# Latent attention: one VectorE instruction per block for scale, mask and row maximum, and both blocks normalised by GpSimd

## The diff under test

On VectorE, the scaling-and-masking instruction over 384 columns and the two row-maximum reductions become two fused instructions, one per block, that read PSUM, add the mask, multiply by the negative scale, write the negated scores and leave their row minimum (the negated maximum). ScalarE's exponential takes scale -1 to match. The multiplication of the first block by its inverse denominator goes from VectorE to GpSimd, ahead of that of the second block, and one semaphore for both blocks is left where there were two.

```diff
                 def transposes(u):
-                    pe.wait_ge(S["scaled_1st"], u + 1)
                     pe.wait_ge(S["scaled"], u + 1)
...
                 def exp(u):
-                    act.wait_ge(S["maxed"], u + 1)
+                    act.wait_ge(S["biased"], u + 1)
                     for i, (lo, hi) in enumerate(((0, P), (P, W))):
                         ins = nc.scalar.activation(sc[:, u % RING, lo:hi], sc[:, u % RING, lo:hi], ACT.Exp,
-                                                   bias=nmax[:, u % RING, i:i + 1],
+                                                   bias=nmax[:, u % RING, i:i + 1], scale=-1.0,
                                                    accum_out=den[:, u % RING, i:i + 1])
...
                 def normalise(u):   # GpSimd
                     pool.wait_ge(S["rden"], u + 1)
                     pool.wait_ge(S["q_add"], min(KU + u + 4, KU + UNITS))
-                    p = sc[:, u % RING, P:W]
-                    nc.gpsimd.tensor_scalar(p, p, den[:, u % RING, 1:2], None, ALU.mult).then_inc(
-                        S["scaled"], 1)
+                    for i, (lo, hi) in enumerate(((0, P), (P, W))):
+                        p = sc[:, u % RING, lo:hi]
+                        ins = nc.gpsimd.tensor_scalar(p, p, den[:, u % RING, i:i + 1], None, ALU.mult)
+                    ins.then_inc(S["scaled"], 1)
...
                     # VectorE, bias_and_max(u)
-                    nc.vector.scalar_tensor_tensor(out=s, in0=bank[2 + u % 2][:, 0:W], scalar=SCALE, in1=mask[:],
-                                                   op0=ALU.mult, op1=ALU.add).then_inc(S["biased"], 1)
-                    dve.wait_ge(S["biased"], u + 1)
                     for i, (lo, hi) in enumerate(((0, P), (P, W))):
-                        ins = nc.vector.tensor_reduce(nmax[:, u % RING, i:i + 1], s[:, lo:hi], AX, ALU.max,
-                                                      negate=True)
-                    ins.then_inc(S["maxed"], 1)
+                        ins = nc.vector.tensor_tensor_reduce(
+                            out=s[:, lo:hi], in0=bank[2 + u % 2][:, lo:hi], in1=mask[:, lo:hi], scale=-SCALE,
+                            scalar=3.0e38, op0=ALU.add, op1=ALU.min, accum_out=nmax[:, u % RING, i:i + 1])
+                    ins.then_inc(S["biased"], 1)

                 def normalise(u):   # VectorE
                     dve.wait_ge(S["exped"], u + 1)
                     nc.vector.reciprocal(den[:, u % RING, :], den[:, u % RING, :]).then_inc(S["rden"], 1)
-                    dve.wait_ge(S["rden"], u + 1)
-                    p = sc[:, u % RING, 0:P]
-                    nc.vector.tensor_scalar(p, p, den[:, u % RING, 0:1], None, ALU.mult).then_inc(
-                        S["scaled_1st"], 1)
```

More of the change, by code:

```diff
@@ L1890, in latent_attention @@
                 "q_rot", "q_add", "s_mm",
-                "biased", "maxed", "exped", "rden", "scaled", "scaled_1st", "p_tr",
+                "biased", "exped", "rden", "scaled", "p_tr",
                 "p_copied", "pv", "o_copied", "y_mm", "y")}
```

## What the kernel has to compute

```python
q_lat = jnp.einsum('bhsd,hdr->bhsr', q_nope, wuk)
scores = jnp.einsum('bhsr,btr->bhst', q_lat, c_kv) + jnp.einsum('bhsd,btd->bhst', q_rope, k_rope[:, 0])
scores = scores / jnp.sqrt(jnp.float32(DN + DR))
causal = jnp.tril(jnp.ones((s, s), dtype=bool))
scores = jnp.where(causal, scores, jnp.finfo(scores.dtype).min)
probs = jax.nn.softmax(scores, axis=-1)
out_lat = jnp.einsum('bhst,btr->bhsr', probs, c_kv)
out = jnp.einsum('bhsr,hdr->bhsd', out_lat, wuv)
...
return out.transpose(0, 2, 1, 3).reshape(b, s, H * DV) @ w_out
```

## The kernel as it stood

| what | before |
|---|---|
| time, median of 3 runs (lowest to highest) | 2962.61 us (2961.04 to 2963.91) |
| profiled execution: span on the chip | 2961.0 us |
| profiled execution's own time | not listed apart from the three runs |
| TensorE matmul busy over the span | 2409.1 us (81%) |
| VectorE / ScalarE / GpSimd busy over the span | 1892.9 / 1044.5 / 1022.9 us |
| scores tile: first and last masking instruction start | 2058.9 and 2534.1 us |

### Its profile

The page is one execution under the profiler, slowest core; times in us unless marked ns, Lnnn a source line. Parts: engine busy times, 40 slices in busy tenths (PEclk is TensorE's granted clock), DMA queues, the critical chain, the costliest instruction groups (busy, mean ns, idle before and its releaser), DMA issues. The chain is left out here.

```text
span 2961.0 us, 37345 instructions
## 1 busy us (share of the span) xinstructions
PE 2409.1 (81%) x13136; PEld 1679.3 (57%) x13136; DVE 1892.9 (64%) x3690; ACT 1044.5 (35%) x2713; POOL 1022.9 (35%) x734
## 2 busy tenths in 40 slices
PE   5888988898968947778713687676999999799998
PEld 5777777687756722222202465354666666477776
DVE  2656656655663279999997655444888888632223
ACT  2444444344434263333320301331555555511112
POOL 3423332422103115555543100102444444255553
PEclk8999999998988956766656788768999999899999
DMA  2100010100003000000000100032000000122221
GB/s 75 37 33 18 22 36 15 36 22 29 1 16 132 1 13 1 0 0 0 0 6 6 52 3 2 20 142 87 1 1 1 1 1 1 46 87 91 89 86 61
DMA packets 20269, 94.28 MB, mean 32 GB/s; under 512 B 3202, under 2 KB 4226, under 8 KB 15666
## 3 DMA queue, kind: packets, MB, share of 16 engines
q1 hardware_dynamic: 20084, 91.90, 9.1%
HBM read 89.79 MB, written 2.10 MB: 31 GB/s over the span
## 5 line engine op out<-in xcount | busy, mean ns | idle before, releaser
L1139 DVE TENSOR_TENSOR_SCAN ssm_state<-ssm_decay,ssm_drive 128x512 f32<-128x512 f32 x128 | 287.7, 2248 | 0.0
L1069 POOL TENSOR_TENSOR ssm_read_out<-ssm_state,ssm_b_and_c 128x512 f32<-128x512 f32 x128 | 208.1, 1626 | 201.6 <-DVE ssm_state L1139 201.6
L1008 PE MATMUL bank<-ssm_read_out,ident 128*128 128x512 f32 x256 | 204.7, 918 | 74.5 <-POOL ssm_read_out L1069 74.4
L589 ACT ACTIVATE gqa_scores<-gqa_scores,gqa_neg_max 128x128 f32<-128x128 f32 (+1 forms) x256 | 114.6, 448 | 395.9 <-DVE gqa_neg_max L687 395.9
L1008 PEld LDWEIGHTS bank<-ssm_read_out,ident 128*128 128x128 f32 x256 | 59.3, 270 | 218.7 <-POOL ssm_read_out L1069 186.9
L2070 POOL TENSOR_TENSOR mla_queries_t<-mla_queries_t,mla_rotated 64x256 f32<-64x256 f32 x128 | 92.9, 726 | 247.2 <-DVE mla_rotated L2114 247.2
L697 DVE TENSOR_SCALAR gqa_scores<-gqa_scores,gqa_denominators 128x128 f32<-128x128 f32 (+1 forms) x256 | 174.9, 726 | 4.6
L2230 POOL TENSOR_TENSOR moe_w_lo<-moe_weights,moe_w_hi 128x1536 fp32r<-128x1536 f32 x40 | 139.8, 3496 | 107.1 <-DVE moe_w_hi L2364 107.1
L1050 ACT ACTIVATE ssm_decay<-ssm_dt,ssm_a 128x512 f32<-128x512 f32 x128 | 92.2, 722 | 230.1 <-DVE ssm_state L1139 230.1
L706 DVE TENSOR_TENSOR gqa_out_t_lo<-bank,gqa_out_t_hi 128x256 fp32r<-128x256 f32 x128 | 54.2, 423 | 172.8 <-ACT gqa_out_t_hi L605 172.3
L259 PE MATMUL bank<-ident,norm_normed 128*128 128x128 f32 x256 | 55.5, 393 | 120.3 <-ACT norm_normed L234 119.8
(11 more groups left out here) (382 smaller groups left out, 7202.0 us busy)
## 6 DMA issues: line engine op xcount, KB each, us to landing
moe_weights<-in_w SPq DMA_DIRECT2D x40, 768.0 KB, 4.3
gqa_weights<-in_Wqkv SPq DMA_DIRECT2D x8, 1536.0 KB, 6.6
gqa_weights<-in_Wo SPq DMA_DIRECT2D x8, 1024.0 KB, 4.7
mla_w_out<-in_w_out SPq DMA_DIRECT2D x8, 1024.0 KB, 6.4
mix_w_qkv<-in_Wqkv SPq DMA_DIRECT2D x3, 1024.0 KB, 4.8
mla_w_q_up_t<-in_w_q_up_nope_t SPq DMA_DIRECT2D x2, 1536.0 KB, 9.0
ffn_down_int<-in_down SPq DMA_DIRECT2D x11, 256.0 KB, 2.7
ffn_gate_int<-in_gate SPq DMA_DIRECT2D x4, 688.0 KB, 5.8
```

The lines of the kernel that those rows point to most:

```text
L589: ins = nc.scalar.activation(sc[:, u % 3, lo:hi], sc[:, u % 3, lo:hi], ACT.Exp, bias=nmax[:, u % 3, i:i + 1], accum_out=den[:, u % 3, i:i ...
L1008: nc.tensor.matmul(bank[c][:], ident[:], hc[:, u % RING, :], start=(n == 0), stop=(n == STATES - 1)).then_inc(S["y_mm"], 1)
L1069: nc.gpsimd.tensor_tensor(hc[:, u % RING, :], hs[:, u % RING, :], bc[:, (u // KC) % RING, 1, :], ALU.mult).then_inc(S["read"], 1)
L1139: nc.vector.tensor_tensor_scan(hs[:, v % RING, :], da[:, v % RING, :], dbx[:, v % RING, :], 0.0, ALU.mult, ALU.add).then_inc(S["scan"], 1)
```

## Timing with the edit

New time over old: 0.9982, so close to no change.

| what | before | after |
|---|---|---|
| time, median of 20 runs (lowest to highest) | 2961.43 us (2957.38 to 2966.73) | 2955.65 us (2952.66 to 2961.75) |
| ratio after / before, 95% interval | | 0.9982 (0.9976 to 0.9989) |
| profiled execution: span | 2961.0 us | 2950.9 us |
| VectorE / GpSimd busy over the span | 1892.9 / 1022.9 us | 1741.3 / 1097.4 us |
| changed stage, first to last scores matmul (L1952) | 475.59 us | 470.46 us |

The kernel is faster by 0.18%, 5.3 us by the ratio: small, but its interval leaves out 1. The two profiled spans differ by more, 10.1 us. The stage holds 5.1 us of that; 2.6 us lie ahead of it and 2.4 us behind it, where nothing was changed, and are the difference of two single executions.

A forecast was written before the change was run, and what follows sets the result against it. TensorE was taken to bound the changed stage; with no matmul removed, only 1 to 2 us of its waits and of fill and drain could be won, giving 2961.0 us, range 2955.5 to 2965.5 us.

The forecast's parts named there:

- That TensorE sets the pace: Changed stage: TensorE was taken as the limiting engine, 199.39 us busy in 200 us at full granted clock.
- The sign that carried this: Changed stage, 480 us: TensorE waits only 3.4 us for ScalarE and 2.8 for GpSimd; VectorE waits 32.7 for TensorE's scores.
- That VectorE would fall to about 2.3 us a pass and GpSimd stay at 2.2 to 2.6: Changed stage: VectorE falls from 3.3 us; GpSimd gains at most 0.93 on 1.64 us, under the 3.74 us pass.
- That none of it is on TensorE's path: Changed stage: probabilities are transposed three passes after their scores, so even half a microsecond more in normalising is covered.
- That 1 to 2 us can be won: Changed stage: the gain counted from TensorE's waits, 6.2 us in all, and a little at fill and drain.
- the fill: Start of the changed stage: with the drain, a little to be won beside TensorE's waits, within 1 to 2 us.
- That the slow side would need fused instructions far slower than their parts: VectorE, changed stage: two fused instructions taking 3 us cost 110 us more, 3070 us; slower by over 0.2%: chance 0.07.
- The 4.6 us a pass named for it: VectorE's pass in the changed stage if the two fused instructions took 3 us, over 128 units.
- The range: Whole kernel: forecast time between 2955.5 and 2965.5 us, around 2961.0 us.
- the likeliest class: Whole kernel: time within 0.2% of before, chance 0.84; faster by over 0.2% had 0.09, slower 0.07.

## Review

### Why the prediction was right, and what it mis-sized

The main cause of the outcome: the change takes 1.2 us a pass from VectorE's busy time (3.35 to 2.15 us), and VectorE was last on only a handful of the 128 passes of this stage. The stage's gain of 5.13 us lies in seven passes at its start (3.83 us) and in two at turns of the batch, where the output of a finished sequence is copied out (0.65 us each); the other 117 full passes took 3.77 us before and after. The kernel went from 2961.43 to 2955.65 us, ratio 0.9982 (0.9976 to 0.9989).

- **That TensorE sets the pace: right.** With four matmuls taken out of each pass, the changed kernel's pass fell from 3.77 to 2.95 us; with VectorE's time put back instead, the steady pass stayed at 3.77 us. The sign that carried this was the waits: TensorE waited 6.2 us in 480 us, VectorE 32.7 us for TensorE.
- **That VectorE would fall to about 2.3 us a pass and GpSimd stay at 2.2 to 2.6: right.** 2.15 and 2.24 us. The two fused instructions take 292 and 419 ns and 83 ns for each maximum read out, and from masking to rotation the queue advances in 0.67 us where it took 1.23.
- **That none of it is on TensorE's path: right for the steady passes, wrong for the start and the turns.** While the pipeline fills, TensorE's passes lack their later parts and VectorE's 3.47 us a pass is the longer one; at a turn the copy and statistics of the finished output, 1.5 us more on VectorE, come on top of a queue with 0.3 us a pass to spare. The first turn cost nothing before either: there the first of the two copies has no statistics ahead of it, 0.9 us less work on VectorE. With four matmuls out of each pass, when every turn cost, the first took 0.8 us less than the others.
- **That 1 to 2 us can be won: this is the term that was mis-sized.** The prediction put TensorE's waits of 6.2 us down to ScalarE (3.4) and GpSimd (2.8), and gave no working for counting only 1 to 2 us of them as won. They fell to 0.9 us. Both engines had been waiting for VectorE: ScalarE's copy stood in its queue behind an exponential that, in one of those passes, waited 1.38 us for VectorE's maximum, and GpSimd's rotation, in another, 1.63 us for VectorE's part of it. The sum of the waits was a good measure, and the likeliest value should have stood close to it; the fill, which the prediction counted on top, held 4.7 of the 6.2 us.
- **That the slow side would need fused instructions far slower than their parts: it did not happen.** They took 0.71 us together against 3 us in that case. The 4.6 us a pass named for it leaves in the maximum over the narrow block, 0.29 us in the trace before; with that taken off too it would have been 4.4 us.
- **The range held, by a hair:** 2955.65 us against a lower end of 2955.5. By the forecast point, 2961.0 us, beside the 2962.61 us then known, the gain was named at 1.6 us; it was 5.3 us by the ratio. That the time came out inside owes something to luck, and so does the likeliest class, within 0.2%: the ratio's interval reaches to 0.24% faster.

Which half did it? Either: with the fused instruction alone the kernel took 0.9984 of the time before (0.9975 to 0.9993), with the move to GpSimd alone 0.9983 (0.9975 to 0.9992). Each half alone brought the pass at the turns to 3.77 us and passes 4 to 7 from 15.70 us to 12.83 and 12.91; both together brought 12.32. Once VectorE was no longer last, taking more from it brought little, 0.5 to 0.6 us in those passes. The move alone helped by 0.17%: GpSimd had time to spare (87.57 of 200 us busy before). With VectorE time put back as idle work (183.26 of 200 us busy, 177.54 in the kernel before), the turns cost 4.45 us again and the kernel took 0.9997 (0.9988 to 1.0006) of the time before. The turns show the cause plainly; in the first passes of that run a slower GpSimd (its rotation took 1.34 us for 0.72) and a granted clock that fell to half (0.50) during a wait of 1.72 us came on top of what VectorE cost.

What stays open: passes 1 to 3 took 7.1 to 7.5 us in the profiles of before, after and the move alone and 8.8 us in those of the kernels with the fused instruction alone and with VectorE's time put back, where the granted clock was 0.50 for longer (7.5 us and more, against less than 5), after a stretch in which TensorE was busy only 0.7 of 2.5 us in all of them; whether the kernels or the single executions differ there wasn't tried.

### What to carry to other kernels

A change that relieves an engine which isn't last in the steady state can still pay where the pipeline fills (3.8 us here) and where extra work comes due (1.3 us at two turns), and the waits of the engine that sets the pace, added up, measure what it can bring: 6.2 us here, beside 5.3 us won. They may not be a strict bound: with VectorE's time put back, TensorE's clock fell to half during a wait of 1.72 us and stayed there for over 5 us behind it; that the wait brought this on isn't shown. Follow such a wait one step further than the name beside it: the engine that is named may itself stand in its queue behind an instruction that waits for the one being relieved, as ScalarE's copy did here (1.38 us for VectorE's maximum). And the same relief was worth 75 us, by one run each, with four matmuls taken out of each pass, 0.8 us of TensorE's time, so the order in which two such changes are tried can decide what each seems to bring.

### What the runs showed of the hardware

- VectorE and GpSimd held each other up. In the kernel before, VectorE's multiplication of 128 columns took 660 ns in the median and overlapped GpSimd's rotation in 125 of 128 units; in the three that met no rotation it took 286 ns. So 0.66 us of VectorE's queue went on an instruction that took 0.29 us where no rotation ran beside it. With VectorE's time put back, GpSimd's rotation took 1353 ns in the median in the 125 units where it overlapped an added VectorE instruction and 724 ns in the three where it didn't.
- GpSimd's multiplication took far more than half the time for half the columns: 606 ns for 128, 928 ns for 256. If 128 columns more are worth the difference, 322 ns, some 280 ns of each are a fixed part, and two per unit pay it twice; that is an estimate from these two means.
- One matmul in the projection costs TensorE three to four times the others, 0.46 us against 0.12 by the estimate below the rows. These are TensorE's rows in a steady pass of the changed kernel:

```profile
2301.25 0.28 PE L102 MATMUL bank<-mla_query_latent_lo,mla_w_query_hi 128*128 128x256 f32 x1
2301.36 0.28 PE L102 MATMUL bank<-mla_query_latent_hi,mla_w_query_lo 128*128 128x256 f32 x1
2301.48 0.28 PE L1941 MATMUL bank<-mla_query_latent_hi,mla_w_query 128*128 128x256 f32 x1
2301.69 0.38 PE L1942 MATMUL bank<-mla_query_latent_lo,mla_w_query 64*128 64x256 f32 x1
2302.00 0.33 PE L1961 MATMUL bank<-ident,mla_scores 128*128 128x128 f32 x1
```

The matmuls of 256 columns on all 128 rows start 0.11 and 0.12 us apart; the one on 64 rows (L1942) starts 0.21 us after its forerunner and the next starts 0.31 us after it. Leaving out it and three full ones took 0.82 us off the pass, so the 64-row one accounts for about 0.46 us, an estimate: 0.82 less three times 0.12.
